# Two attention layers in one program: value products in two groups for each unit, maxima and normalisation one step sooner

### What does this kernel compute?

```
scores = jnp.einsum('bgrqd,bgkd->bgrqk', qg, k) * SCALE
scores = jnp.where(causal, jnp.finfo(scores.dtype).min, scores)
attn = jax.nn.softmax(scores, axis=-1)
out = jnp.einsum('bgrqk,bgkd->bgrqd', attn, v)
```

### What does the change do?

The diff moves four things in the order by hand, and no instruction is added or removed:

```diff
-    TOPS_AT, TURN_AT, WEIGH_AT = 2, 5, (4, 6, 8, 9)
+    TOPS_AT, TURN_AT, WEIGH_AT = 1, 5, {5: (0,), 9: (1, 2, 3)}
...
                         if n in WEIGH_AT and weigh:
-                            weigh_values(u - 1, (j + 3) % 4, WEIGH_AT.index(n), first_weigh)
+                            for kb in WEIGH_AT[n]:
+                                weigh_values(u - 1, (j + 3) % 4, kb, first_weigh)
...
-                        if n == 1 and tops:
+                        if n == 0 and tops:
                             split_tops(u + 1, (j + 1) % 4, first_tops)
-                        if n == 3 and turn:
+                        if n == 2 and turn:
                             normalise(u - 2, first_norm)
```

### What does the profiler show before the change?

How to read it: one execution, slowest core, us unless ns; L and a number is a source line. 1 busy time by engine, 2 the same in 40 slices (tenths; PEclk the granted TensorE clock), 3 DMA queues, 4 the chain that set the end, 5 groups by cost and what they waited for, 6 DMA issues and landing times. The chain is left out here.

```text
span 2401.0 us, 44539 instructions
## 1 busy us (share of the span) xinstructions
PE 2084.7 (87%) x15328; PEld 1612.0 (67%) x15328; DVE 1642.8 (68%) x3066; ACT 1280.1 (53%) x2221; POOL 711.1 (30%) x688
## 2 busy tenths in 40 slices
PE   5969777999986899869998567999985499999998
PEld 4758633555555788769998223454454399999998
DVE  2867756787835776636665697777735777777775
ACT  2434443666653444235554233666642088888885
POOL 1423200232310000037886001222310145555553
PEclk8989888999998899979999787999987799999999
DMA  3000024221203000086565343122104367777774
GB/s 124 1 0 0 0 80 111 55 57 51 58 1 111 1 1 1 22 200 103 116 98 66 103 109 79 52 58 50 50 1 129 123 202 223 221 223 221 220 223 96
DMA packets 176772, 218.55 MB, mean 91 GB/s; under 512 B 34057, under 2 KB 152498, under 8 KB 176242
## 3 DMA queue, kind: packets, MB, share of 16 engines
q1 hardware_dynamic: 146290, 175.19, 23.8%
q0 software_dynamic: 30336, 41.44, 10.6%
HBM read 161.25 MB, written 54.79 MB: 90 GB/s over the span
## 5 line engine op out<-in xcount | busy, mean ns | idle before, releaser
L1414 ACT ACTIVATE L_attn_probs<-L_attn_ps_t 128x512 f32<-128x512 f32 x640 | 370.2, 599 | 233.6 <-PE L_attn_ps_t L1332 228.5
L1314 PE MATMUL L_attn_ps_m<-L_attn_k,L_attn_q 96*128 96x512 bf16 (+3 forms) x1024 | 277.5, 312 | 35.0 <-DMA L_attn_k<-L_k_parts 29.3
L1279 POOL TENSOR_SCALAR_AFFINE_SELECT L_attn_probs<-L_attn_probs 128x512 f32<-128x512 f32 x256 | 153.3, 635 | 452.9 <-ACT L_attn_probs L1414 452.9
L1332 PE MATMUL L_attn_ps_t<-L_attn_q,L_attn_k 98*128 98x512 bf16 (+3 forms) x1024 | 245.7, 301 | 3.4 <-ACT L_attn_probs L1414 3.1
L1314 PEld LDWEIGHTS L_attn_ps_m<-L_attn_k,L_attn_q 96*128 96x128 bf16 x1024 | 102.2, 100 | 205.1 <-issue 156.2
L2462 POOL DMA_INDIRECT out<-L_experts_result,L_moe_give x78 | 161.3, 2068 | 208.5 <-DVE L_experts_result L2634 196.6
L1455 DVE TENSOR_REDUCE L_attn_top<-L_attn_ps_m 128x2 f32<-128x1024 f32 x128 | 156.6, 1223 | 73.7 <-PE L_attn_ps_m L1316 71.5
L1316 PE MATMUL L_attn_ps_m<-L_attn_causal,L_attn_ident 128*128 128x128 bf16 x1024 | 198.4, 225 | 0.0
L1356 PE MATMUL L_attn_ps_v<-L_attn_probs,L_attn_v 128*32 128x512 f32 (+3 forms) x2048 | 193.5, 453 | 3.6 <-POOL L_attn_probs L1279 3.0
L2741 POOL DMA_INDIRECT L_experts_token<-L_moe_rows,L_moe_take x80 | 81.6, 1019 | 377.4 <-POOLq L1778 325.2
L2480 PE MATMUL L_experts_ps_y<-L_experts_w_high,L_experts_hT_low 128*128 128x256 f32 x624 | 179.6, 288 | 0.0
(11 more groups left out here) (435 smaller groups left out, 6042.8 us busy)
## 6 DMA issues: line engine op xcount, KB each, us to landing
L_staged_w<-L_ffn_w SPq DMA_DIRECT2D x78, 1024.0 KB, 7.7
L_attn_q<-L_q_parts SPq DMA_DIRECT2D x64, 192.0 KB
L_attn_q<-L_q_parts SPq DMA_DIRECT2D x64, 128.0 KB
L_moe_rows<-L_moe_ln_normed SPq DMA_DIRECT2D x16, 512.0 KB, 3.0
L_q_parts<-L_qkv_q_parts SPq DMA_DIRECT2D x32, 192.0 KB, 2.9
L_q_parts<-L_qkv_parts SPq DMA_DIRECT2D x32, 192.0 KB, 3.1
load_ring<-x SPq DMA_DIRECT2D x8, 512.0 KB, 4.0
L_attn_q<-L_q_parts SPq DMA_DIRECT2D x64, 64.0 KB
```

Source lines behind the costliest of these rows:

```text
L1279: return pool.affine_select(out=block, in_=block, compare_op=ALU.is_ge, fill=0.0, base=0, pattern=columns, channel_multiplier=-1)
L1314: pe.matmul(bank[:, at:at + width], q[j][0:96, head, qb * P:(qb + 1) * P], k[j][0:96, 0:width], start=True, stop=False)
L1332: last = pe.matmul(bank[:, at:at + width], k[j][0:98, kb * P:(kb + 1) * P], q[j][0:98, head, kb * P:S], start=True, stop=True)
L1414: act.activation(probs[j % 2][:, place[unit], :], ps_t[:, n % 2, :], ACT.Exp, scale=scale).then_inc(exped, 1)
```

### How long did it take before?

| | |
|---|---|
| median of 3 runs | 2397.37 us |
| the profiled execution | 2402.66 us |
| its span on the core | 2401.0 us |
| granted TensorE clock over the span | 0.925 |
| TensorE (PE) busy | 2084.7 us, 87% |
| VectorE (DVE) busy | 1642.8 us, 68% |
| ScalarE (ACT) busy | 1280.1 us, 53% |
| GpSimd (POOL) busy | 711.1 us, 30% |
| exponentials, L1414, x640 | 370.2 us busy, 233.6 us idle before them |
| value products, L1356, x2048 | 193.5 us busy |

### Faster or slower?

Change in run time: -1.4%.

The changed kernel takes 2362.65 us (median of 4 runs, 2355.43 to 2368.83) against 2397.04 us before (4 runs): ratio 0.9857, 95% interval 0.9827 to 0.9887, so 34 us less, and 27 to 41 us by the interval. The forecast was 2370 us in a range of 2359 to 2385. The profiled execution took 2361.37 us, its span is 2359.7 us.

The account below looks back on a forecast made before the run. TensorE was taken as the bound; 0.44 - 0.04 = 0.40 us a unit gave 11.6 us in layer 2 and, with its 0.20, 16.0 in layer 3: 27.6 us off 2397.37, so 2370 us, range 2359 to 2385.

Parts of the forecast that it names:

- The bound: In the two attention layers TensorE sets the pace, busy 243.40 of 245 us and 241.49 of 246 us.
- Part 1: Value products of blocks 1 to 3 merged into one group after the 10th piece: gain 0.44 us a unit.
- New holds: TensorE waiting for ScalarE and VectorE in the denser steps: 0.04 us a unit lost, at most 0.12.
- The ends of the layers: A few units at either end of a layer without maxima: put at nothing, within 1.5 us either way.
- Part 2: Block 0's value group moved from the 5th to the 6th piece, behind the turned outputs: nothing gained.
- Part 3: Maxima turned and split one step sooner, giving 0.61 us of slack; the old place would hold TensorE 0.7 us.
- Part 4: Normalisation one sweep sooner, into VectorE's idle time: layer 3's extra 0.20 us a unit go.
- Rival 1: TensorE waits for ScalarE and VectorE in the dense steps, taking half the 0.40 us at most: 2381 us; chance 0.09.
- Rival 2: Each joint inside the merged group costs 0.25 us, leaving only layer 3's 4.4 us: 2393 us; chance 0.06.
- Rival 3: Granted clock halves in the merged value group, so its stream takes twice as long: about +48 us, 2445; chance 0.07.
- Rival 4: Late split delays turned outputs and the 6th-piece value group: each 0.1 us costs 5.8 us; chance counted with Rival 1.
- What would show it: Signs for: period near 8.7 us in both layers, no gaps between blocks; against: waits over 0.1 us, clock under 0.95.

Follow-up runs that it names:

- e5: Against the changed kernel: key block 1 in its own value group after the 8th piece, three groups instead of two; 2373.56 us, period 8.81 us.
- e10: The changed kernel run once more, unchanged, beside its variants; 2363.94 us, period 8.60 us.
- e1: Against the changed kernel: only the regrouping kept; maxima turned, split and outputs normalised at their old, later places; 2406.15 us, period 9.40 us.
- e4: Against the changed kernel: only the turn and split of the maxima back at their later places, normalisation still early; 2405.54 us, one run.
- e8: Against the kernel before the change: only the normalisation moved ahead of the 4th reduction; 2395.63 us, one run, period 9.09 us in both layers.
- e3: Against the changed kernel: only the normalisation put back behind the 4th reduction; 2362.50 us, one run, period 8.60 us in both layers.
- e6: Against the changed kernel: all four key blocks in one value group after the 10th piece; 2360.86 us, period 8.60 us.
- e9: Against e6: maxima turned and split two steps later, outputs turned after the 9th piece, normalised behind the 4th reduction; 2370.58 us, period 8.67 us.

### Why was the prediction right?

- *The bound.* TensorE at 0.99 and more of two stretches. It still is, and all that was gained is time in which it streamed nothing. Shown by the rows after and by e5.
- *Part 1, the groups.* The mechanism was right and the size of one term off. The joint was put at 0.03 us, from the trace's only joints. It measures some 0.005 each: 1.44 us for blocks 1 to 3 together, where their times alone, less two constants, give 1.43. (The 1.53 us that the forecast names as a sign is not the sum of its own terms, 1.28 + 0.15 + 0.06 = 1.49.) The Trainium skill, "TensorEngine Tiling (Array Packing)", Key Properties, says that changing the tiling mode, not just the tile, drains TensorE. By that rule the prediction had free joints and 0.50 us a unit; the joints agree with it, and layer 2 lost 0.50. That last match is in part luck, as the next point shows.
- *New holds.* The starts of all products in layer 2, as means over 21 units before and 22 after, give the balance. The two groups that went gave 0.48 us (2 x 0.245, less 0.01 for the joints). New holds took 0.07 where 0.04 was forecast: 0.04 at step 5 and 0.03 at step 9. Old holds that the sum did not count went as well, 0.08: 0.03 behind the masking, and 0.05 at step 3, which the prediction saw as a small wait and left out of the gain. Together 0.49. Of the 0.10 us between the forecast period of 8.69 and 8.59 the joints are thus some 0.05, and the rest is a term that was left out, made smaller by one put too low. 58 x 0.10 = 5.8 us of the 6.8 between 27.6 and 34.4; what is left is within what the medians tell. All of it is read from rows; no run took the old holds away one by one.
- *The ends of the layers* were put at nothing. In layer 2 the last three units took 21.9 us before and 20.0 in e10, so 1.8 us a layer can be theirs; in the profiled execution of the changed kernel they took 21.5, with the clock at 0.81 from 662 to 671 us.
- *Part 2.* Block 0 at its new place: 1.00 us as before. Right.
- *Part 3, the split.* That it has to come sooner, or TensorE waits some 0.7 us, was worked out and is shown by e1 and e4: 0.81 us a unit more, 0.78 of it ahead of the turned outputs and 0.03 within them. Without it the change would have lost 9 us instead of gaining 34.
- *Part 4, the normalisation.* Its slack was near (1.3 us ahead of the next unit's third step; the turned maxima, which the working left out, want the fifth reduction 0.1 us sooner), and layer 3's 0.20 us went. Its early place is enough to remove them in the old order (e8) but not needed in the new one (e3): the prediction named one of two sufficient causes. The sum counted the 0.20 us once, so the total did not suffer.
- *Rival 1 (pace of two buffers)* took the 0.07 us above with two groups, and a whole group's 0.25 us with one (e6, e9). *Rival 2 (joints as dear as groups)* is out: 1.44 us for three blocks. *Rival 3 (the clock)*: granted 1.00 in both stretches, and 2.29 us of value products on end in e6 did not lower it either, nor did the turned outputs beside block 0. Of the two rows at the end of this section, in the columns of the earlier trace rows, the first is e6's layer 2. The second is the changed kernel's last four blocks of layer 3, the place whose half clock before gave this rival its price; they now run at 1.00. (Its +48 us should have been 58 x 0.88 - 4.4 = 47.) *Rival 4 (held by a late split)* is e1, and didn't come with 0.69 us of slack.
- *What would show it.* The forecast named a gain as large in layer 2 as in layer 3 as a sign against it: 0.50 and 0.70, as it should be.

```profile
437.00:660.00 223.00, 223.00 (x2198) 130.38 (x2198) 180.07 (x286) 161.34 (x286) 66.26 (x130) 1.00 0.21 55
...
1722.90:1725.20 2.30, 2.23 (x32) 0.94 (x32) 0.55 (x2) 0.00 (x0) 0.02 (x1) 1.00 0.00 0
```

### What carries over to other kernels?

Where TensorE is the bound, read what a small group of tiled products costs from the starts of the products around it, as a line through two group sizes: the part that doesn't scale is paid per group, and grouping saves it without touching a product. Then ask what was hidden behind the old gaps: an order that is denser on one engine moves every deadline of the others, and here one wait, a split one reduction too late, turned a gain of 34 us into a loss of 9. Stop merging when the waits for the other engines' buffers equal the cost of a group.

### What did the runs show of the hardware?

- A group of value products on strips of 32 columns costs 0.25 us beside its stream when full-width products stand on both sides (0.10 in, 0.15 within), for one block, two, three and four alike: 0.79, 0.79, 1.44 and 2.29 us for 3, 3, 6 and 10 times 0.213 us of stream. A joint between blocks cost some 0.005 us at a granted clock of 1.00. What the 0.25 us consist of, emptying the array or a weight load that can't run ahead (the loads of block 0 start at 547.67, together with its products), no run here separates.
- Turned outputs (f32, full width) in front of a value group are no cheaper neighbours than bf16 scores: 547.14 to 547.67 is 0.53 us, 0.44 of it their own, so 0.09 us of entry. Nor is it the number format that costs: these f32 products themselves stand behind bf16 scores, and their 0.44 us are four passes of 0.107 us (half of 0.213) and 0.01.
- The same edit on VectorE was worth 0.20 us a unit in one order (e8) and nothing in the other (e3).
